# Flamingo block: h of batches 4 to 7 turned by VectorE through DRAM, attention of the next group early in TensorE's list, q sent in the middle of a group

### What is the reference?

```python
sim = softmax(ctx @ layernorm(x).T * 128 ** -0.5, axis=1)  # [c, d]: token c of ctx, token d of x; softmax over c
x1 = x + tanh(g_xattn) * (sim @ ctx)
h = layernorm(x1)
route = top_k(h @ gate_w, 2)[0].sum(-1, keepdims=True)
shared = (relu(h @ up_w) ** 2) @ down_w                    # 512 -> 1024 -> 512
routed = (((h @ fc1_w) @ expert_w) * route) @ fc2_w        # 512 -> 256 -> 256 -> 512
out = x1 + tanh(g_ffn) * (layernorm(shared + routed) * ln_gamma + ln_beta)
```

### What was edited?

For batches 4 to 7, h is written to DRAM, read back as blocks and turned by VectorE; `transpose_h` is left only for the first two groups. In the groups 1 and 2 TensorE does the scores and the attention of the next group between the four `up` parts. q of the next group, which was made in `normed` at the end of a group, is made in a buffer of its own: by ScalarE for group 2, by VectorE in the middle of the group for group 3. The turns of ctx and q move to the end of the group before, and the exponentials of groups 2 and 3 stay in `down_bank`. The lists of the engines and of the DMA queue are written anew for this.

```diff
+        h_blocks = raw[:, PIECES.index("down0") % RING, :].rearrange("p (b c w) -> p b c w", b=PAIR, c=BLOCKS)
+        hT_whole = raw[:, PIECES.index("down1") % RING, :].rearrange("p (b k t) -> p b k t", b=PAIR, k=KH)
+        q_sent = raw[:, PIECES.index("down2") % RING, :].rearrange("p (b d) -> p b d", b=PAIR)
+        h_scratch = nc.dram_tensor("h_scratch", [PAIR, P, HID], F32, kind="Internal").ap()
...
         def exp_at(n, b):
-            return down_bank[b][:, 0:TOK] if is_first(n) else tok_bank[:, b * TOK:(b + 1) * TOK]
+            return tok_bank[:, b * TOK:(b + 1) * TOK] if is_second(n) else down_bank[b][:, 0:TOK]
...
                     sp.wait_ge(lo_ready["fc1"], lo_done("fc1"))
-                sp.dma_start(q_scratch[b], normed[:, b, :]).then_inc(q_written[b], 16)
+                sp.dma_start(q_scratch[b], q_sent[:, b, :]).then_inc(q_written[b], 16)
+            def write_h(n, b):
+                sp.wait_ge(h_ready, nth(n, b))
+                sp.dma_start(h_scratch[b], normed[:, b, :]).then_inc(h_written[b], 16)
+            def load_h_blocks(n, b):
+                sp.wait_ge(h_written[b], 16 * (n - 1))
+                for a in range(BLOCKS):
+                    sp.dma_start(h_blocks[quarter(a), b, :, :], blocks_of(h_scratch[b])[a]
+                                 ).then_inc(h_blocks_loaded[b], 16)
 
...
                 load_ctx(2, b)
-            for g in range(GROUPS - 1):
-                store(g, 0)
-                if g + 2 < GROUPS:
-                    for b in range(PAIR):
-                        write_q(g + 2, b)
-                    for b in range(PAIR):
-                        load_q_blocks(g + 2, b)
-                store(g, 1)
-                if g + 3 < GROUPS:
-                    for b in range(PAIR):
-                        load_x(g + 3, b)
-                    for b in range(PAIR):
-                        load_ctx(g + 3, b)
-                        load_ctx_blocks(g + 3, b)
+            for b in range(PAIR):
+                write_q(2, b)
+            for b in range(PAIR):
+                load_q_blocks(2, b)
+            for b in range(PAIR):
+                load_x(3, b)
+            for b in range(PAIR):
+                store(0, b)
+            for b in range(PAIR):
+                load_ctx(3, b)
+                load_ctx_blocks(3, b)
+            for b in range(PAIR):
+                write_h(2, b)
+                load_h_blocks(2, b)
+            for b in range(PAIR):
+                write_q(3, b)
+            for b in range(PAIR):
+                load_q_blocks(3, b)
+            for b in range(PAIR):
+                store(1, b)
+            for b in range(PAIR):
+                write_h(3, b)
+                load_h_blocks(3, b)
+            for b in range(PAIR):
+                store(2, b)
             store(GROUPS - 1, 0)
             for a in range(2):
...
             def down(g, b, j):
 
-                if j == 0 and not is_last(g):
+                if j == 0 and is_first(g):
                     pe.wait_ge(exp_ready, nth(g, b) + PAIR)
+                elif j == 0 and not is_last(g):
+                    pe.wait_ge(probs_lo_ready, nth_split(g, b) + PAIR)
...
                 routed(g, 1)
 
+            def both(g):
+                n = g + 1
+                up(g, 0)
+                up(g, 1)
+                scores(n, 0)
+                scores(n, 1)
+                up(g, 2)
+                attend(n, 0)
+                up(g, 3)
+                attend(n, 1)
+                latent(g, 0)
+                down(g, 0, 0)
+                latent(g, 1)
+                transpose_latent(g, 0)
+                down(g, 0, 1)
+                transpose_latent(g, 1)
+                down(g, 0, 2)
+                down(g, 0, 3)
+                routed(g, 0)
+                for j in range(UPS):
+                    down(g, 1, j)
+                routed(g, 1)
...
                        hT_hi_ready)
+            def shifted_q(n, b):
+                act.wait_ge(shift_x_ready, b + 1)
+                act.wait_ge(lo_ready["down2"], lo_done("down2"))
+                act.activation(q_sent[:, b, :], xs[:, PAIR * n + b, :], ACT.Identity, bias=shift_x[:, b:b + 1]
+                               ).then_inc(q_ready, 1)
+            def whole_hT_hi(n, b):
+                act.wait_ge(hT_made, nth(n, b))
+                act.wait_ge(lat_made, nth(n, b) - PAIR)
+                copied(hT_hi[:, :, tokens(b)], hT_whole[:, b, :, :], hT_hi_ready)
 
             def hT_hi_half(a):
...
+                    shifted_q(n + 1, b)
                 hT_hi_part(n, 0)
                 hT_hi_part(n, 1)
+            def both(g):
+                n = g + 1
+                relu(g, 0)
+                square(g, 0)
+                v_hi_part(n, 0)
+                relu(g, 1)
+                square(g, 1)
+                exponentials(n, 0)
+                exponentials(n, 1)
+                v_hi_part(n, 1)
+                relu(g, 2)
+                square(g, 2)
+                relu(g, 3)
+                square(g, 3)
+                scaled(g, 0)
+                scaled(g, 1)
+                latT_hi_part(g, 0)
+                latT_hi_part(g, 1)
+                whole_hT_hi(n, 0)
+                whole_hT_hi(n, 1)
 
...
                 turn_blocks(qT[:, b, :, :], q_blocks[:, b, :, :], q_blocks_loaded[b], n, b, qT_ready)
+            def turn_h(n, b):
+                def turned_is_free():
+                    if n == 2:
+                        dve.wait_ge(lo_ready["down1"], lo_done("down1"))
+                    else:
+                        dve.wait_ge(hT_lo_ready, nth(n, b) - PAIR)
+                turn_blocks(hT_whole[:, b, :, :], h_blocks[:, b, :, :], h_blocks_loaded[b], n, b, hT_made, turned_is_free)
+            def whole_hT_lo(n, b):
+                dve.wait_ge(hT_hi_ready, nth(n, b))
+                rest(hT_lo[:, :, tokens(b)], hT_whole[:, b, :, :], hT_hi[:, :, tokens(b)], hT_lo_ready)
+            def shift_of_x(n, b):
+                wait_apart(dve, x_loaded[b], 16 * (n + 1))
+                layernorm_moments("x", xs[:, PAIR * n + b, :], n, b)
+                dve.tensor_scalar(shift_x[:, b:b + 1], moments["x"][:, b, 0:1], -1.0, None, ALU.mult
+                                  ).then_inc(shift_x_ready, 1)
+            def make_q_sent(n, b):
+                wait_apart(dve, x_loaded[b], 16 * (n + 1))
+                layernorm_moments("x", xs[:, PAIR * n + b, :], n, b)
+                dve.tensor_scalar(q_sent[:, b, :], xs[:, PAIR * n + b, :], moments["x"][:, b, 0:1], None, ALU.subtract
+                                  ).then_inc(q_ready, 1)
+            def x_var(n, b):
+                dve.wait_ge(exp_ready, nth(n, b) - PAIR)
+                dve.tensor_scalar(rstd["x"][:, b, :], moments["x"][:, b, 1:2], EPS, float(TOK), ALU.add, ALU.mult
+                                  ).then_inc(var_ready["x"], 1)
 
...
                     dve.wait_ge(qT_made, nth(n, b))
                 else:
-                    dve.wait_ge(qT_ready, nth(n, b))
-                dve.tensor_scalar(normed[:, b, :], x1_whole(n, b), moments["x1"][:, b, 0:1],
-                                  rstd["x1"][:, b, :], ALU.subtract, ALU.mult).then_inc(h_ready, 1)
+                    if n == 2:
+                        dve.wait_ge(hT_made, nth(n, b) - PAIR)
+                    x1 = x1.rearrange("p (k a r) -> p k a r", k=KH, a=BLOCKS)
+                    to = to.rearrange("p (a k r) -> p k a r", k=KH, a=BLOCKS)
+                dve.tensor_scalar(to, x1, moments["x1"][:, b, 0:1], rstd["x1"][:, b, :], ALU.subtract, ALU.mult
+                                  ).then_inc(h_ready, 1)
...
+            def turn_next(n):
+                for b in range(PAIR):
+                    turn_ctx(n, b)
+                for b in range(PAIR):
+                    turn_q(n, b)
...
+                qT_part(n, 0)
+                shift_of_x(n + 1, 0)
...
                 router_weight(g, 1)
+                shift_of_x(n + 1, 1)
                 latT_lo_part(g, 0)
...
+                for b in range(PAIR):
+                    x_var(n + 1, b)
                 make_h(n, 1)
...
+                turn_next(n + 1)
+                y_stats(g, 1)
+                make_out(g, 1)
+            def both(g):
+                n = g + 1
+                square_lo_part(g, 0)
+                score_max(n, 0)
+                score_max(n, 1)
+                square_lo_part(g, 1)
+                make_probs(n, 0)
+                make_probs(n, 1)
+                add_attended(n, 0)
+                x1_stats(n, 0)
+                square_lo_part(g, 2)
+                make_h(n, 0)
+                add_attended(n, 1)
+                x1_stats(n, 1)
+                router_weight(g, 0)
+                square_lo_part(g, 3)
+                make_h(n, 1)
+                router_weight(g, 1)
                 if n + 1 < GROUPS:
                     for b in range(PAIR):
-                        make_q(n + 1, b)
+                        make_q_sent(n + 1, b)
```

(107 more changed lines are left out.)

### Where does the old version spend its time?

The page is one execution under the profiler, slowest core; times in us unless marked ns, Lnnn a source line. Parts: engine busy times, 40 slices in busy tenths (PEclk is TensorE's granted clock), DMA queues, the critical chain, the costliest instruction groups (busy, mean ns, idle before and its releaser), DMA issues.

```text
span 153.4 us, 2772 instructions
## 1 busy us (share of the span) xinstructions
PE 145.3 (95%) x952; PEld 130.8 (85%) x952; DVE 93.4 (61%) x225; ACT 63.8 (42%) x120; POOL 56.3 (37%) x67
## 2 busy tenths in 40 slices
PE   7799899999999999999999999999999999999960
PEld 7574599999888899998888899998888999988960
DVE  1657877747587798537777897365875613141524
ACT  3368599977421118663103057462011165520000
POOL 1127899999819614400144018000163100000101
PEclk9999999999999999999999999999999999999998
DMA  4999998875100055760000344000000110000102
GB/s 143 261 352 363 339 395 268 230 134 150 46 2 0 9 208 163 262 188 1 0 2 0 120 157 136 0 0 0 0 0 0 73 68 0 0 2 4 68 0 68
DMA packets 14416, 16.16 MB, mean 105 GB/s; under 512 B 1732, under 2 KB 9412, under 8 KB 14404
## 3 DMA queue, kind: packets, MB, share of 16 engines
q1 hardware_dynamic: 13876, 15.49, 31.3%
q0 software_dynamic: 528, 0.52, 2.2%
HBM read 12.34 MB, written 3.15 MB: 101 GB/s over the span
## 4 chain that ended last, share of the span: by engine, by line
PE 90%; DMA 3%; DVE 3%; SPq 1%; issue 1%; DVEq 0%
PE down_bank L453 12%; PE down_bank L451 12%; PE down_bank L452 12%; PE up_bank L453 8%; PE up_bank L452 7%; PE up_bank L451 7%; PE down_bank L492 5%; PE lat_bank L451 4%; PE lat_bank L452 4%; PE lat_bank L453 4%; DMA ctx<-in_ctx_dram 3%; PE tok_bank L458 2%; PE ctx_bank L458 1%; PE ctx_bank L453 1%; PE ctx_bank L452 1%; PE ctx_bank L451 1%
## 5 line engine op out<-in xcount | busy, mean ns | idle before, releaser
L451 PE MATMUL down_bank<-down_hi,act_hi 128*128 128x512 f32 (+1 forms) x72 | 27.9, 388 | 0.0
L451 PE MATMUL up_bank<-hT_hi,up_hi 128*128 128x256 f32 x96 | 27.3, 284 | 0.0
L453 PE MATMUL up_bank<-hT_hi,up_lo 128*128 128x256 f32 x96 | 27.2, 283 | 0.0
L452 PE MATMUL up_bank<-hT_lo,up_hi 128*128 128x256 f32 x96 | 27.2, 283 | 0.0
L453 PE MATMUL down_bank<-down_hi,act_lo 128*128 128x512 f32 (+1 forms) x72 | 26.5, 369 | 0.0
L452 PE MATMUL down_bank<-down_lo,act_hi 128*128 128x512 f32 (+1 forms) x72 | 26.4, 367 | 0.0
L1219 POOL TENSOR_TENSOR rstd_x<-rstd_x,neg_half 128x1 f32<-128x1 f32 x16 | 9.3, 602 | 39.2 <-DVE rstd_x L937 33.2
L1219 POOL TENSOR_TENSOR rstd_y<-rstd_y,neg_half 128x1 f32<-128x1 f32 x8 | 4.4, 548 | 45.7 <-DVE rstd_y L937 39.3
L451 PEld LDWEIGHTS up_bank<-hT_hi,up_hi 128*128 128x128 f32 x96 | 18.4, 191 | 0.2
L452 PEld LDWEIGHTS up_bank<-hT_lo,up_hi 128*128 128x128 f32 x96 | 18.4, 191 | 0.1
L453 PEld LDWEIGHTS up_bank<-hT_hi,up_lo 128*128 128x128 f32 x96 | 18.4, 191 | 0.0
(11 more groups left out here) (163 smaller groups left out, 337.7 us busy)
## 6 DMA issues: line engine op xcount, KB each, us to landing
xs<-in_x_dram SPq DMA_DIRECT2D x8, 256.0 KB, 4.1
ctx<-in_ctx_dram SPq DMA_DIRECT2D x8, 256.0 KB, 3.9
raw<-in_L_ffn_up_w_dram SPq DMA_DIRECT2D x4, 512.0 KB, 8.0
raw<-in_L_ffn_down_w_dram SPq DMA_DIRECT2D x4, 512.0 KB, 5.5
out_dram<-xs SPq DMA_DIRECT2D x7, 256.0 KB, 2.1
raw<-in_L_ffn_fc_w_dram SPq DMA_DIRECT2D x2, 512.0 KB, 7.6
raw<-in_ctx_dram SPq DMA_DIRECT2D x16, 64.0 KB, 3.1
q_scratch<-normed SPq DMA_DIRECT2D x4, 256.0 KB, 2.0
```

Source lines behind the costliest of these rows:

```text
L451: pe.matmul(to, a_hi, b_hi, start=begins, stop=False)
L452: pe.matmul(to, a_hi, b_lo, start=False, stop=False)
L453: mm = pe.matmul(to, a_lo, b_hi, start=False, stop=ends)
```

### How long did it take before?

| what | before |
|---|---|
| median of three runs | 155.08 us |
| the profiled execution, its own time | 155.22 us |
| its span in the trace | 153.4 us |
| TensorE matmuls, busy | 145.3 us, 95% |
| VectorE / ScalarE / GpSimd, busy | 61% / 42% / 37% |
| chain that ended last, TensorE's share | 90% |
| scores of batches 2, 4 and 6 begin at | 32.87, 65.55 and 98.18 us |
| a `scores` call / a `latent` call | 0.89 / 1.46 us |
| `up` of group 2 begins, its four parts end | 86.51, 98.18 us |
| granted clock of TensorE, mean | 0.996 |

### What happened to the run time?

Change in run time: +1.7%.

The changed kernel takes 157.59 us, median of six executions (157.05 to 159.26), beside 155.20 us for the kernel before on the same chip: ratio 1.0174, 95% interval 1.0139 to 1.0209. The profiled execution is the 159.26 us one.

The account below looks back on a forecast made before the run. TensorE was taken to bound the kernel, with 90% of the chain of waits. 155.1 - 1.76 + 2.5 + 0.35 + 1.0 = 157.2, lowered to 156.9 us; range 154.5 to 158.3.

Parts of the forecast that it names:

- The turns of h lie on the path and are worth 1.76 us: TensorE's list: four calls turning h, 0.44 us each, removed for two groups and on the path, so -1.76 us.
- The trip of h through DRAM is hidden: h of batch 5 ready about 19 us into a group of some 32, about 10 us more needed; no cost.
- +2.5 us at the second latent transpose of group 1: TensorE, ready at about 21.0 us, waits for latT_lo until 23.5, behind two q preparations on VectorE: +2.5 us.
- +0.35 us at the second latent transpose of group 2: No q made in this group; latT_lo starts 0.87 us after the route, leaving a TensorE wait of +0.35 us.
- +0.5 us at the second latent product in each group: Attention's add and statistics precede the first router weight on VectorE; the product waits about 0.5 us per group, +1.0 together.
- 0.3 us off its own sum of 157.2: Final step: the summed 157.2 us lowered to 156.9, the 0.5 us waits being the least certain terms.

### Why was the forecast right, and where its terms were off?

The main cause: VectorE's new list puts the two q preparations of the next group (3.04 us) ahead of the subtraction that frees the latent's bank, and TensorE stood 2.63 us for it in group 1. With these preparations moved behind the two subtractions, and nothing else changed, the kernel took 155.49 us beside 154.78 for the kernel before, against 157.59 beside 155.20 with them ahead. The forecast was 156.9 us, slower; measured were 157.59, a ratio of 1.0174 (1.0139 to 1.0209). The waits were where the forecast put them. That the median came within 0.7 us of it is in part luck: the forecast has no term for the clock, and on the second chip the same kernel's 158.78 us lies above the forecast's range of 154.5 to 158.3.

- **The turns of h lie on the path and are worth 1.76 us.** Right. Four calls of 0.44 us left TensorE's list. With all large waits taken out the kernel ran 1.39 us shorter over groups 1 and 2 than before; with the same turns put back as idle work it lost 1.61 us again.
- **The trip of h through DRAM is hidden.** Right. The forecast had h of batch 5 ready 19 us into the group and about 10 us of trip; the trace has 18.3 us and the last split 28.6 us into it (72.3 and 82.6, from a start at 54.03), 7.9 us ahead of the first product that can read it.
- **+2.5 us at the second latent transpose of group 1.** Right: 2.63. VectorE's second route was forecast to end 20.0 us into the group and latT_lo 23.5; they ended at 20.2 and 23.6. The Trainium skill says in "TensorE: Matmul & The Clock Gate", section "Architectural detail: the array is 16× 32×32, not 1× 128×128", that the queues of ScalarE and VectorE are strictly first in, first out. By that rule a ready subtraction can't pass a q preparation, and the trace agrees: latT_hi was done at 75.03, latT_lo began at 77.20.
- **+0.35 us at the second latent transpose of group 2, where no q is made.** It measured 0.50 (start to start 0.73 less 0.23): too low by 0.15.
- **+0.5 us at the second latent product in each group.** It measured 0.44 in each: the first router weight stands behind the statistics of x1. The forecast took 0.3 us off its own sum of 157.2 because it trusted these terms least. That step was wrong, since they were there; 157.2 would have been nearer.
- **Not in the sum: the clock after the wait.** In the profiled execution the products behind the long wait started 0.43 us apart instead of 0.23, which is the 1.2 GHz level of the clock against 2.4; the granted clock was 0.60 in the mean from 77.7 to 82.0 us, and 1.00 before the wait and after 82. Keeping TensorE at work during the same 2.63 us, with 11 matmuls that nothing reads, held the clock and took 1.56 us off the group (36.47 to 34.91). TensorE's loop over groups 1 and 2 was written out for this; group 2, written out too, kept its length (32.80 us beside 32.81). In these executions the waiting cost its own length and then this. The Trainium skill gives in "TensorE: Matmul & The Clock Gate", section "Part 1: The HAM clock gate (the "warmup" mystery)", two levels of the clock, set by how busy TensorE has been, and says that the number of slow matmuls at the start of the same kernel differs from run to run. The traces show both levels, here in the middle of a kernel.

The account, without the clock's part: -1.76 + 2.63 + 0.50 + 0.88 = +2.25 us, and the stretches of groups 1 and 2 in the kernel with 11 idle matmuls are 34.91 + 32.80 - 32.63 - 32.71 = +2.37 us longer than before. The medians, 157.59 and 155.20, are 2.39 us apart, but so close a match is partly chance: the two slowest of the six executions raise the first (the other four have a median of 157.31), and on the second chip the medians of the kernel with 11 idle matmuls and of the kernel before, 157.75 and 155.04, are 2.71 us apart. Four of the six executions behind 157.59 are between 157.05 and 157.84, with a mean clock of 0.995 to 0.999. The other two, 158.65 and 159.26, carry a further 1 to 2 us at a mean clock of 0.985 and 0.986; the trace of the second shows it as the stretch at half clock. On the second chip all six were at 158.35 or more, at 0.985 to 0.989. How often the fall comes is not settled: it stands in both traces of the changed kernel, and for the other executions only the time and the mean clock are known.

With the waits out, by the q work behind the two subtractions, a router weight ahead of the statistics and a latent transpose one `down` part later, the idea of the change held: 153.03 us beside 154.78, ratio 0.9904 (0.9868 to 0.9939). The change was slow mainly for the order of VectorE's list and the waits that came of it, and not for what it sent through DRAM.

### What carries over to other kernels?

When TensorE never waits, work taken from it is worth its length only if every engine that feeds it stays ahead; lay out the helper engine's list from the group's start, instruction by instruction, and ask what each thing TensorE waits for stands behind. Work that nobody needs until the next group (here the q preparations: they end at 77.3 us and the scores that use them begin at 96.27) goes behind the short instructions that release a buffer. A bank shared by two batches makes such a short instruction a gate: here the second transpose waits for the first's subtraction, a 0.41 us instruction that stood behind the q work and so held TensorE up for 2.63 us.

### What did the runs show of the hardware that was not expected?

- One idle stretch of 2.63 us of TensorE, in a kernel that is otherwise busy throughout, was followed by products at half the clock in both traces of the changed kernel, and with the idle time filled by 11 matmuls it was not. The cost was 1.56 us, more than half of the wait itself.
- The fall didn't begin at the same place: in one trace the first product behind the wait was already slow (from 77.92), in the other five products behind it still started 0.23 to 0.31 us apart, and the slow ones came after them (from 79.30).
- The mean granted clock of a whole execution separates the executions of one kernel, but not those of different kernels. In the changed kernel the eight executions at 158.35 us or more had 0.985 to 0.989 and the four at 157.84 or less had 0.995 to 0.999. But the kernel with all large waits taken out had 0.990 in an execution of 152.89 us; there the granted clock was 0.81 from 145 to 150 us, where TensorE had only 1.06 us of work left. The clock has to be read in the stretch that matters.
- A float32 matmul of 128x128 by 128 columns counts as two records of the trace and took 0.224 us (20 of them took 4.47 us), so a filler sized by one record was twice too long.
